# Value products in groups of four instead of two in a one-core attention and expert kernel

## The chip, the core and the metric

The kernel runs on one core of one Trainium2 chip. The metric is device time in microseconds (us) of one execution. Two runs of the kernel before took 1079.70 and 1090.65 us, median 1085.18 us.

## What is computed

A block of three residual parts on x of 2048 tokens by 128 features, in float32. The first and the last part are an expert layer: tokens are taken in groups of 32, each of 128 expert sets picks the token with its highest logit, a small two-layer network with relu is applied, and half of the result is added. The change touches only the middle part, causal attention with 16 heads of 64 features, whose keys and values come from a latent of 64 features:

```python
q = rope(split_heads(x @ wq.T))                       # 16 heads of 64
kv_latent = x @ w_kv_down.T                           # 2048 x 64
k = rope(split_heads(kv_latent @ w_k_up.T))
v = split_heads(kv_latent @ w_v_up.T)
scores = q @ k.T / 8 + causal
out = softmax(scores) @ v
x = x + merge_heads(out) @ wo.T
```

## The kernel before, in words

Five instruction streams are written out by hand: TensorE (PE), ScalarE (ACT), VectorE (DVE), GpSimd (POOL) and the DMA queue of SP. Each stream runs in its own order; semaphores hold it where another one has to be ahead. Attention goes through the heads two at a time, in 8 pairs p = 0 to 7; pairs 1 to 6 are three rounds of a loop over two pairs. A pair has four units b = 0 to 3, one for each block of 512 queries. A unit has 4b + 4 steps (4, 8, 12, 16, so 40 in a pair), one for each tile of 128 keys. "Step 2, 3" below means unit 2, step 3.

The work of one step:
- `scores` (PE, line 900): the scores of both heads, as four products for each head (three for precision and one that subtracts a bound on each row's maximum). They use half of the array's rows for each head (the records say 64\*128) and write one *duo*, two banks of PSUM.
- `exps` (ACT, line 1173): one exponential over the duo, into one of 8 slots of `probs` in SBUF. Its end frees the duo.
- POOL adds the slot to row sums (line 583); on the last four steps of a unit, which lie on the diagonal, it first zeroes what is masked (line 566).
- `pv` (PE, line 880), the value product: the latent tile times the slot, accumulated over the unit in bank 6. It uses half of the array's columns for each head (128\*64). It waits for the exponential and, on the diagonal, for POOL's mask. One step's product over 512 queries is four records; the last three steps of a unit have 384, 256 and 128 queries.

When a unit's last value product is done, ACT copies bank 6 to SBUF (`copy_out`, line 1162), behind the exponential of step 1 of the next unit. Value products of step 0 wait for that copy.

There are only three duos. Between the steps stand other tasks, which a table (`PLAN`) puts before or behind the value products of a step, and most of them need a duo too:
- `max` (PE lines 816 and 822, DVE line 1415): a rough score product for later, whose row maxima DVE reduces; the reduction frees the duo.
- `proj` and `split` (PE line 799, ACT line 1148, DVE lines 1395 to 1408): a projection to queries or keys for a later pair, turned by four copies on ACT, rotated and split in two by five operations on DVE. The last of these frees the duo.
- `outproj` (PE line 848, DVE line 1444): the output projection of the unit before, added to x by eight operations on DVE, the last of which frees the duo.
- `rowsum` (PE line 861), `shift` (PE line 834) and `colmax` need no duo.

Which duo each use takes is fixed when the program is made (`lay_out_duos`). That planner gives each use the duo that it expects to be free first, with a rough duration for each task; it puts 1.9 us on PE after each odd step (`pe += 1.9 * (t[1] % 2)`), which stands for two value products. `own_duo` makes PE wait until that duo's use before has been read.

The steps of units 2 and 3 around which the prediction turns, in PE's order (d0 to d2 are the duos, [PV] the value products):

```
2,3: scores d2, max d0, max d1, [PV], max d2, max d0    2,4: scores d1, outproj d2    2,5: scores d0, [PV], max d1
2,7: scores d1, max d0, max d2, [PV], max d1    2,8: scores d0    2,9: scores d2, proj d1, [PV], shift
2,11: scores d2, [PV]    3,0: scores d0, proj d2    3,1: scores d1, [PV]    3,2: scores d0, rowsum, outproj d1, proj d0
3,3: scores d2, max d1, proj d1, [PV], max d2    3,4: scores d0    3,5: scores d2, [PV]
3,7: scores d1, proj d0, [PV], max d2    3,8: scores d1, proj d2    3,9: scores d1, [PV]
3,15: scores d1, max d2, [PV]    next pair 0,0: scores d1, max d2, shift    0,1: scores d0, max d1, [PV]
```

The opening of attention runs unit 0 of pair 0 among other work, with scores and exponentials at its four steps and the value products of steps 0 and 1 after the last. In the last pair the tasks for a next pair fall away, and parts of the second expert layer stand between the steps of unit 3.

Of the kernel before, what the change touches and what calls it, by code (L numbers as in the profile page):

```python
# [33 lines left out]
PAIRS = H // 2  # L34
# [75 lines left out]
def in_order(b, i=None):  # L110

    for step in range(UNIT_STEPS[b]) if i is None else [i]:
        for place in range(2):
            for n, task in enumerate(TASKS[b][step][place]):
                yield (b, step, place, n), task
# [30 lines left out]
def done_here(t, b, first, last_pair):  # L146

    if t[0] in PREPARING:
        return not (last_pair and for_next(t, b))
    return not (first and b == 0)  # L150
# [135 lines left out]
def masks_until(p, b, i):  # L286
    return 32 * p + 8 * b + 2 * (i - 4 * b + 1)
# [11 lines left out]
def wait(eng, sem, value):  # L299

    if not isinstance(value, int) or value > 0:
        eng.wait_ge(sem, value)
# [23 lines left out]
def macaron_kernel(nc, x_in, wq, w_kv_down, w_k_up, w_v_up, wo, controller, f1, bias, f2,  # L326
                   rope_cos, rope_sin, tie, out):
    persistent, ffn_memory, attn_memory = ExitStack(), ExitStack(), ExitStack()
    with persistent:
# [126 lines left out]
        def after_exp(eng, p, b, i):  # L456

            at, p = step_at(b, i), counted_in(p, b)
            eng.wait_ge(duo_free[duo_of(at, p)], same_duo_before(at, p) + 1)
# [136 lines left out]
        def _(pe):  # L596
# [39 lines left out]
            def turn_xn(k, c):  # L636

                for i in range(TPC * c, TPC * c + TPC):
                    pe.wait_ge(xn_ready, NT * k + i + 1)
                    last = nc.tensor.transpose(psum[:, turn_bank(k, c), P * (i % 4):P * (i % 4) + P], xn[:, i, :],  # L640
                                               ident[:, :])
                last.then_inc(xT_mm, 1)

            def logits_of(f, c):

                pe.wait_ge(xT_ready, NC * 2 * f + c + 1)
                nc.tensor.matmul(psum[:, logit_bank(f, c), :], ctrl_sb[:, :], xnT[:, 512 * c:512 * c + 512],
                                 start=True, stop=True).then_inc(logit_mm, 1)

            def turn_choice(f, c):  # L650

                pe.wait_ge(permT_ready, NC * f + c + 1)
                if f == 0:
                    pe.wait_ge(wprep_out, 5 if c == 0 else 6 if c == 1 else 8)
                for t in range(TPC):
                    i = TPC * c + t
                    last = nc.tensor.transpose(psum[:, choice_bank(f, c), P * t:P * t + P], permT[:, P * i:P * i + P],
                                               ident[:, :])
                last.then_inc(perm_mm, 1)

            def choice_copied(f, c):
                pe.wait_ge(perm_act, 2 * (NC * f + c + 1))
                pe.wait_ge(perm_dve, 2 * (NC * f + c + 1))
# [202 lines left out]
            def pv(p, b, i):  # L866

                if i < 0:
                    b, p = (b - 1, p) if b > 0 else (NC - 1, p - 1)
                    i += UNIT_STEPS[b]  # L870
                n = STEPS * p + UNIT_START[b] + i
                diag = i - 4 * b
                q0 = 128 * max(diag, 0)
                after_exp(pe, p, b, i)
                if diag >= 0:
                    wait(pe, masked, masks_until(p, b, i))
                if i == 0:
                    wait(pe, o_ready, 4 * p + b)
                for h in range(2):
                    last = nc.tensor.matmul(psum[64 * h:64 * h + 64, 6, q0:512], latent[:, i, :],  # L880
                                            probs[:, (UNIT_START[b] + i) % SLOTS, h, q0:512],
                                            start=i == 0, stop=diag == 3, tile_position=(0, 64 * h))
                last.then_inc(pv_done, 1)

            def scores(p, odd, b, i):

                k_hi, k_lo = k_his[odd], k_los[odd]
                n = STEPS * p + UNIT_START[b] + i
                q0 = 128 * max(i - 4 * b, 0)
                cols = slice(512 * b + q0, 512 * b + 512)  # L890
                keys = slice(P * i, P * i + P)
                if i == 0:

                    pe.wait_ge(shift_ready, 2 * (4 * p + b + 1))
                duo = own_duo(step_at(b, i), counted_in(p, b))
                heads = [slice(64 * h, 64 * h + 64) for h in range(2)]

                for part, (k, q) in enumerate(((k_hi, q_hi), (k_hi, q_lo), (k_lo, q_hi), (None, shift_rows))):
                    for h, rows in enumerate(heads):
                        done = nc.tensor.matmul(psum[:, duo + h, q0:512], ones[rows, :] if k is None else k[rows, keys],  # L900
                                                q[rows, cols], start=part == 0, stop=part == 3,
                                                tile_position=(64 * h, 0))
                done.then_inc(scores_ready, 1)

            def pair_steps(p, odd, first, last_pair):
                for b in range(NC):
                    for i in range(UNIT_STEPS[b]):
                        stepped = first and b == 0
                        if not stepped:
                            scores(p, odd, b, i)  # L910
                        for at, t in in_order(b, i):
                            if at[2] == 0 and done_here(t, b, first, last_pair):
                                task(at, t, p, odd)
                        if i % 2 == 1 and not stepped:
                            pv(p, b, i - 3)
                            pv(p, b, i - 2)
                        for at, t in in_order(b, i):
                            if at[2] == 1 and done_here(t, b, first, last_pair):
                                task(at, t, p, odd)
                        if last_pair and b == NC - 1:  # L920
                            for t in EARLY.get(i, ()):
                                if t[0] == "turn":
                                    if t[1] == 0:

                                        pe.wait_ge(duo_free[2], USES[2].total)
                                    else:
                                        pe.wait_ge(xT_ready, 2 * NC + t[1])
                                    turn_xn(2, t[1])
                                elif t[0] == "logits":
                                    if t[1] > 0:  # L930
                                        pe.wait_ge(logit_sum, NC + t[1])
                                    else:
                                        pe.wait_ge(rinv_ready, ROWSUMS.total - 1)
                                        pe.wait_ge(shift_ready, 2 * SHIFTS.total)
                                    logits_of(1, t[1])
                                elif t[0] == "flip":
                                    if t[1] > 0:
                                        choice_copied(1, t[1] - 1)
                                    turn_choice(1, t[1])

            for at, t in opening():
                if t[0] == "turn":
                    if t[1] >= 2:
                        pe.wait_ge(xT_ready, NC + t[1] - 1)
                        pe.wait_ge(xT_hi_ready, t[1] - 1)
                    turn_xn(1, t[1])
                elif t[0] == "latents":
                    pe.wait_ge(xT_ready, NC + 2 * (t[1] + 1))
                    pe.wait_ge(xT_hi_ready, 3)
                    wait(pe, latent_ready, t[1])  # L950
                    latents(t[1])
                elif t[0] == "step":
                    if t[1] == 0:
                        pe.wait_ge(xT_ready, 2 * NC)
                        pe.wait_ge(xT_hi_ready, NC)
                    scores(0, 0, 0, t[1])
                    if t[1] == 3:
                        pe.wait_ge(latent_ready, 2)
                        pv(0, 0, 0)
                        pv(0, 0, 1)  # L960
                else:
                    task(at, t, -1, 1)
            pair_steps(0, 0, True, False)
# [1 line left out]
                pair_steps(2 * two + 1, 1, False, False)  # L965
                pair_steps(2 * two + 2, 0, False, False)
            pair_steps(PAIRS - 1, 1, False, True)
            pv(PAIRS, 0, -2)
            pv(PAIRS, 0, -1)

            dispatch(1, range(0, 2))
            pe.wait_ge(logit_sum, NC + 3)
# [561 lines left out]
```

## Time and profile before

| | |
|---|---|
| two runs | 1079.70 and 1090.65 us, median 1085.18 us |
| the profiled execution, its own time | 1086.68 us |
| its span, first to last instruction | 1085.0 us |
| mean granted TensorE clock | 0.943 |
| PE busy | 998.1 us, 92% |
| DVE, POOL, ACT busy | 748.3, 676.1, 569.4 us |

The span is divided as follows: the first expert layer ends and attention opens by some 129 us; pairs 1 to 6 start at 239, 348, 462, 572, 684 and 796 us; pair 7 starts at 904 us, and the second expert layer follows. In the rows below, a line of a timeline gives the start, the duration, the engine, the line of the kernel, the operation, what it writes and reads, shape and count; a bracket holds the engine's idle time before it and what ended that. Runs of the same instruction are merged. Matmuls are pipelined and the ends of their records overlap, so on PE the distance from one start to the next tells what an instruction costs.

### The profile page before, as it was taken

Reading aid. Unit: us, or ns where it says so; the run is one execution under the profiler, and the core shown is the slowest. Engines: PE = TensorE matmul, PEld = TensorE weight load, DVE = VectorE, ACT = ScalarE, POOL = GpSimd, SP = SyncE. Lnnn points to the kernel's source line nnn. Section 1 sums busy time; section 2 is a strip of 40 time slices with the busy share of each in tenths; the row PEclk is TensorE's granted clock in tenths of the full one; section 3 lists DMA queues with packets and bytes.
Section 4 is the critical chain, followed back from the end, with each engine's and each line's share of the span. In section 5 each row is a group of like instructions: output and inputs, shape, how many; then the busy total and the mean of one; then the engine's idle time right before and its main releaser. Section 6 shows DMA issues by size and latency. Waiting matters only on the chain.

```text
span 1085.0 us, 20633 instructions
## 1 busy us (share of the span) xinstructions
PE 998.1 (92%) x7614; PEld 607.2 (56%) x7614; DVE 748.3 (69%) x1257; ACT 569.4 (52%) x849; POOL 676.1 (62%) x579
## 2 busy tenths in 40 slices
PE   4886699999999999989999999999999999998868
PEld 3675455555655565465545654656465546554447
DVE  9658767667766776758676867676678676774374
ACT  6635444664476446544655366535654564445553
POOL 1001256696679666957786778668767876685700
PEclk9995789999999899999999999999999999898899
DMA  8020000000000000000000000000000000000221
GB/s 256 2 79 1 0 2 1 2 1 2 2 2 1 1 1 1 2 2 1 1 1 2 2 1 1 3 2 1 1 1 2 1 1 2 1 2 1 73 84 40
DMA packets 11520, 15.62 MB, mean 14 GB/s; under 512 B 2624, under 2 KB 7968, under 8 KB 11168
## 3 DMA queue, kind: packets, MB, share of 16 engines
q1 hardware_dynamic: 11424, 14.29, 4.4%
q8 instruction: 66, 1.08, 0.4%
q14 instruction: 30, 0.25, 0.1%
HBM read 13.24 MB, written 1.05 MB: 13 GB/s over the span
## 4 chain that ended last, share of the span: by engine, by line
PE 70%; DVE 13%; ACT 10%; issue 5%; POOL 2%; ACTq 0%; DVEq 0%; POOLq 0%
PE psum L900 22%; PE psum L880 21%; PE psum L816 8%; DVE row_max L1415 4%; PE psum L861 4%; ACT probs L1173 4%; ACT psum L1148 4%; PE psum L735 2%; PE psum L848 2%; PE psum L799 2%; PE psum L834 2%; POOL rowacc L583 1%; DVE psum L1400 1%; DVE rope_a L1395 1%; PE psum L760 1%
## 5 line engine op out<-in xcount | busy, mean ns | idle before, releaser
L583 POOL TENSOR_TENSOR rowacc<-probs,rowacc 128x1024 f32<-128x1024 f32 (+3 forms) x264 | 521.4, 1975 | 84.9 <-ACT probs L1173 61.0
L1173 ACT ACTIVATE probs<-psum 128x1024 f32<-128x1024 f32 (+1 forms) x320 | 282.5, 897 | 358.3 <-PE psum L900 352.5
L1415 DVE TENSOR_REDUCE row_max<-psum 128x2 f32<-128x1024 f32 (+2 forms) x320 | 331.5, 1062 | 152.8 <-PE psum L816 79.7
L880 PE MATMUL psum<-probs,latent 128*64 128x512 f32 (+3 forms) x1280 | 283.1, 566 | 0.6 <-POOL probs L566 0.6
L1148 ACT COPY psum<-psum 32x512 f32<-32x512 f32 x256 | 141.4, 552 | 27.8 <-PE psum L799 21.8
L583 POOL TENSOR_TENSOR rowacc<-probs 128x1024 f32<-128x1024 f32 x24 | 57.1, 2379 | 155.7 <-ACT probs L1173 155.7
L880 PEld LDWEIGHTS psum<-probs,latent 128*64 128x64 f32 x1280 | 81.7, 143 | 128.6 <-issue 116.7
L900 PE MATMUL psum<-q_hi,k_even 64*128 64x512 f32 (+3 forms) x640 | 127.8, 401 | 10.3 <-ACT probs L1173 4.1
L900 PE MATMUL psum<-q_hi,k_odd 64*128 64x512 f32 (+3 forms) x640 | 127.5, 400 | 9.1 <-issue 3.1
L900 PE MATMUL psum<-shift_rows,ones 64*128 64x512 f32 (+3 forms) x640 | 119.5, 369 | 0.0
L1395 DVE TENSOR_TENSOR rope_a<-psum,cos_sb 128x512 f32<-128x512 f32 x64 | 44.0, 688 | 70.2 <-ACT psum L1148 68.5
L900 PEld LDWEIGHTS psum<-q_hi,k_even 64*128 64x128 f32 x640 | 61.7, 189 | 45.4 <-issue 20.4
L900 PEld LDWEIGHTS psum<-q_hi,k_odd 64*128 64x128 f32 x640 | 61.3, 188 | 45.4 <-issue 24.5
L566 POOL TENSOR_SCALAR_AFFINE_SELECT probs<-probs 128x128 f32<-128x128 f32 x256 | 69.2, 294 | 23.2 <-ACT probs L1173 23.2
L816 PE MATMUL psum<-k_even,q_hi 64*128 64x512 f32 (+3 forms) x320 | 70.2, 453 | 8.9 <-DVE k_even L1408 6.2
L1444 DVE SCALAR_TENSOR_TENSOR x_sb<-psum,rinv,x_sb 128x128 f32<-128x128 f32 x256 | 72.0, 344 | 8.0 <-PE psum L848 6.4
L816 PE MATMUL psum<-k_odd,q_hi 64*128 64x512 f32 (+3 forms) x320 | 66.7, 430 | 2.7 <-DVE x_sb L1444 1.2
L900 PEld LDWEIGHTS psum<-shift_rows,ones 64*128 64x128 f32 x640 | 61.9, 189 | 10.1
L861 PEld LDWEIGHTS psum<-ones_col,rowacc 128*128 128x128 f32 x512 | 62.0, 196 | 7.2 <-issue 5.8
L861 PE MATMUL psum<-ones_col,rowacc 128*128 128x1 f32 x512 | 62.9, 253 | 0.0
L816 PEld LDWEIGHTS psum<-k_even,q_hi 64*128 64x128 f32 x320 | 32.0, 197 | 53.8 <-issue 31.9
L900 PE MATMUL psum<-q_lo,k_odd 64*128 64x512 f32 (+3 forms) x320 | 59.6, 368 | 0.0
(124 smaller groups left out, 1178.6 us busy)
## 6 DMA issues: line engine op xcount, KB each, us to landing
f_sb<-in_L_ffn_f_dram SPq DMA_DIRECT2D x2, 2048.0 KB, 9.6
x_sb<-in_L_attn_x_dram SPq DMA_DIRECT2D x4, 256.0 KB, 3.7
cos_sb<-in_rope_cos_dram SPq DMA_DIRECT2D x4, 256.0 KB, 4.7
sin_sb<-in_rope_sin_dram SPq DMA_DIRECT2D x4, 256.0 KB, 5.4
out_dram<-x_sb SPq DMA_DIRECT2D x4, 256.0 KB, 2.3
interT<-in_L_attn_wq_dram SPq DMA_DIRECT2D x1, 512.0 KB, 5.0
interT<-in_L_attn_wo_dram SPq DMA_DIRECT2D x1, 512.0 KB, 4.7
interT<-in_L_attn_w_k_up_dram SPq DMA_DIRECT2D x1, 256.0 KB, 5.8
```

The lines of the kernel that those rows point to most:

```text
L566: kept = nc.gpsimd.affine_select(out=slot[:, h, q0:q0 + P], in_=slot[:, h, q0:q0 + P], compare_op=ALU.is_ge, fill=0.0, base=0, pattern=[[1 ...
L583: nc.gpsimd.tensor_tensor(acc, slot[:, :, q0:512], before, ALU.add).then_inc(acc_done, 1)
L735: last = nc.tensor.matmul(psum[:, j % 4, 4 * G * k:4 * G * k + 4 * G], f2_sb[:, 2 * j + k, :], hidden[:, j, :, G * k:G * k + G], start=Tru ...
L816: last = nc.tensor.matmul(psum[:, bank + h, 0:n], q_hi[rows, q0:q0 + P], k_hi[rows, 512 * c:512 * c + n], start=True, stop=c < blk, tile_p ...
L861: last = nc.tensor.matmul(psum[:, 7, TPC * h + tt:TPC * h + tt + 1], rowacc[:, b % 2, h, P * tt:P * tt + P], ones_col[:, :], start=True, s ...
L880: last = nc.tensor.matmul(psum[64 * h:64 * h + 64, 6, q0:512], latent[:, i, :], probs[:, (UNIT_START[b] + i) % SLOTS, h, q0:512], start=i ...
L900: done = nc.tensor.matmul(psum[:, duo + h, q0:512], ones[rows, :] if k is None else k[rows, keys], q[rows, cols], start=part == 0, stop=pa ...
L1148: nc.scalar.copy(psum[to:to + 32, bank + 1, :], psum[of:of + 32, bank, :]).then_inc(turned_ready, 1)
L1173: nc.scalar.activation(probs[:, (UNIT_START[b] + i) % SLOTS, :, q0:512], psum[:, 2 * duo:2 * duo + 2, q0:512], ACT.Exp, scale=DH ** -0.5). ...
L1395: nc.vector.tensor_tensor(rope_a[:, kind, :], straight, cos_sb[:, cols], ALU.mult).then_inc(cos_part, 1)
L1415: nc.vector.reduce_max(row_max[:, :, tt, blk % 2, c:c + 1], psum[:, 2 * turn:2 * turn + 2, 0:n], AX_X).then_inc(duo_free[turn], 1)
L1444: added = nc.vector.scalar_tensor_tensor(out=tok, in0=psum[:, 2 * turn + h, P * tt:P * tt + P], scalar=rinv[:, TPC * h + tt:TPC * h + tt + ...
```

## The change

Value products are issued at every fourth step (1, 5, 9, 13), four at a time, for the steps five to two back. Before, two at a time were issued at every odd step, for the steps three and two back. What was issued at steps 3, 7, 11 and 15 goes into the group two steps later; after the last step of the last unit, and so at step 1 of the next unit, the group holds the four diagonal products. The opening's two products go into the first such group. `lay_out_duos`, the plan of tasks, the 8 slots and all other streams stay as they are.

```diff
@@ -911,9 +911,9 @@
-                        if i % 2 == 1 and not stepped:
-                            pv(p, b, i - 3)
-                            pv(p, b, i - 2)
+                        if i % 4 == 1 and not stepped:
+                            for ago in range(5, 1, -1):
+                                pv(p, b, i - ago)
@@ -956,8 +956,6 @@
                     if t[1] == 3:
                         pe.wait_ge(latent_ready, 2)
-                        pv(0, 0, 0)
-                        pv(0, 0, 1)
@@ -965,8 +963,8 @@
             pair_steps(PAIRS - 1, 1, False, True)
-            pv(PAIRS, 0, -2)
-            pv(PAIRS, 0, -1)
+            for ago in range(4, 0, -1):
+                pv(PAIRS, 0, -ago)
```

## Rows read from the trace of the kernel before

**Rows 1.** The page: busy time of the engines, and shares of the last chain.

```profile
PE 998.1 (92%) x7614; PEld 607.2 (56%) x7614; DVE 748.3 (69%) x1257; ACT 569.4 (52%) x849; POOL 676.1 (62%) x579
...
PE 70%; DVE 13%; ACT 10%; issue 5%; POOL 2%; ACTq 0%; DVEq 0%; POOLq 0%
```

**Rows 2.** Busy by stretch, pair 6: length; PE, PEld, DVE, ACT, POOL; clock; DMA.

```profile
795.70:904.10 108.40, 104.68 (x796) 61.51 (x794) 78.33 (x121) 59.80 (x86) 82.06 (x70) 1.00 0.00 1
```

**Rows 3.** Waits of PE in pairs 1 to 6: total, times, longest.

```profile
PE psum L900 <- ACT probs L1173: 6.0, 11, 1.1
...
PE psum L900 <- DVE row_max L1415: 0.8, 5, 0.2
```

**Rows 4.** Timeline of PE around the value products at step 2,5, pair 3.

```profile
512.90 0.39 PE L900 MATMUL psum<-q_hi,k_odd 64*128 64x512 f32 x2
513.13 0.40 PE L900 MATMUL psum<-shift_rows,ones 64*128 64x512 f32 x2
513.45 1.94 PE L880 MATMUL psum<-probs,latent 128*64 128x512 f32 x8
515.32 0.50 PE L816 MATMUL psum<-k_odd,q_hi 64*128 64x512 f32 x2
515.66 0.39 PE L900 MATMUL psum<-q_hi,k_odd 64*128 64x512 f32 x2
```

**Rows 5.** Timelines of PE and DVE, steps 2,3 and 2,4.

```profile
508.05 1.94 PE L880 MATMUL psum<-probs,latent 128*64 128x512 f32 x8
...
510.56 0.39 PE L900 MATMUL psum<-q_hi,k_odd 64*128 64x512 f32 x2
...
507.74 2.36 DVE L1415 TENSOR_REDUCE row_max<-psum 128x2 f32<-128x1024 f32 x2 [0.17 <-PE psum L816]
```

**Rows 6.** Timelines of PE and DVE, steps 3,3 and 3,4.

```profile
544.03 0.50 PE L900 MATMUL psum<-q_hi,k_odd 64*128 64x512 f32 x2 [0.29 <-DVE q_lo L1408]
...
543.29 0.69 DVE L1408 TENSOR_TENSOR q_lo<-psum,q_hi 128x512 fp32r<-128x512 f32 x1
```

**Rows 7.** Timelines of PE and DVE, steps 2,7 to 2,9.

```profile
522.73 0.50 PE L799 MATMUL psum<-xT_hi,w_hi 128*128 128x512 f32 x1
...
519.76 0.95 DVE L1415 TENSOR_REDUCE row_max<-psum 128x2 f32<-128x768 f32 x1
521.19 1.23 DVE L1415 TENSOR_REDUCE row_max<-psum 128x2 f32<-128x1024 f32 x1 [0.49 <-PE psum L816]
```

**Rows 8.** Timelines of PE and ACT, steps 2,11 and 3,0.

```profile
527.14 1.72 PE L880 MATMUL psum<-probs,latent 128*64 128x512 f32 x8
528.80 0.49 PE L900 MATMUL psum<-q_hi,k_odd 64*128 64x512 f32 x2
...
527.42 0.60 ACT L1173 ACTIVATE probs<-psum 128x512 f32<-128x512 f32 x1
```

**Rows 9.** Timelines of PE and ACT, steps 3,7 to 3,9.

```profile
555.77 0.50 PE L900 MATMUL psum<-q_hi,k_odd 64*128 64x512 f32 x2 [0.22 <-ACT probs L1173]
...
551.57 2.29 ACT L1148 COPY psum<-psum 32x512 f32<-32x512 f32 x4
554.70 1.02 ACT L1173 ACTIVATE probs<-psum 128x1024 f32<-128x1024 f32 x1 [0.84 <-PE psum L900]
```

**Rows 10.** Timelines of PE and ACT, step 3,15 and step 0,0 of the next pair.

```profile
572.46 0.50 PE L900 MATMUL psum<-q_hi,k_even 64*128 64x512 f32 x2
...
570.80 0.38 ACT L1173 ACTIVATE probs<-psum 128x256 f32<-128x256 f32 x1
```

**Rows 11.** Timeline of PE, steps 1,1 and 1,2.

```profile
480.23 0.87 PE L880 MATMUL psum<-probs,latent 128*64 128x256 f32 x8
482.19 0.50 PE L900 MATMUL psum<-q_hi,k_odd 64*128 64x512 f32 x2 [1.09 <-ACT probs L1173]
```

**Rows 12.** Busy time by stretch in step 0,3, pair 3 (columns as in rows 2).

```profile
467.45:470.86 3.41, 3.41 (x28) 2.50 (x26) 2.14 (x3) 0.54 (x2) 3.24 (x6) 1.00 0.03 5
470.86:474.27 3.41, 3.41 (x26) 2.15 (x22) 1.53 (x2) 0.00 (x0) 1.86 (x4) 0.50 0.00 0
```

## The prediction

> **What bounds the kernel now.** I read the page first: PE is busy for 92% of the span and holds 70% of the chain that ended last [rows 1]. A busy share is only an average, so I went to the stage that the change touches, by stretches: pair 6, at full clock, takes 108.40 us, and PE is busy for 104.68 of them, against 82.06 for POOL, 78.33 for DVE and 59.80 for ACT [rows 2]. Then the waits of PE, which are eight groups over the six pairs from 6.0 us down to 0.8 [rows 3]: even eight times 6.0 would be 8 us a pair. So PE goes nearly without a stop, through an order in which each wait for another engine has been filled with PE work. The value products are the largest such filler: 20 groups of two in a pair, which need nothing but exponentials of long before. What matters is therefore less what the products cost than what they cover. For that I went through the timelines of pair 3 step by step, and for each use of a duo behind the products of steps 3, 7, 11 and 15 I asked when the use before it was read out: the distance is the slack that PE has there.
>
> **What is removed: changes of the array's division.** Score products start 0.23 us apart (512.90 to 513.13), the first value product 0.32 after the last score product, and the first product behind the group holds PE for 0.34 instead of 0.23 [rows 4]. So each group of value products costs some 0.1 us going in and 0.1 coming out, beside its own 1.87. Groups go from 160 to 80: 80 times 0.2 is 16 us at most, if PE can use them; two neighbours that are projections lose half of theirs.
>
> The Trainium skill has a rule for this place (TensorEngine Tiling (Array Packing), Key Properties): a change of the tiling mode drains the array. The trace agrees in kind, at the 0.1 us of rows 4; taken alone the rule says that fewer changes are faster, which is the first rival below.
>
> **What is moved: 1.87 us of cover.** The work of the value products stays the same, 8 records of 0.234 us each for two full steps [rows 4], or 1.66 for a diagonal pair of 512 and 384 queries (527.14 to 528.80) [rows 8]. But at steps 3, 7, 11 and 15 they go from between the uses of duos to behind the next two steps. The use that follows can then start earlier only by its slack; the products are paid in full two steps later, where all three duos have long been read and nothing needs cover. The net of a place is the moved 1.87 or 1.66 us less what the tightest use behind can gain, and the saved array changes are inside that: where a wait decides, they are worth nothing. The places, with pair 3's rows:
>
> - Step 2,3 to 2,5. The scores of 2,4 start at 510.56 on d1, whose maximum is the second of two reductions that run without a break from 507.74 to 510.10 [rows 5]. Both were issued ahead of the moved products, so they end no earlier: gain 0.46, net 1.87 - 0.46 = +1.41.
> - Step 3,3 to 3,5. The scores of 3,4 wait, even now, for the split of a projection, which ends at 543.98; they start at 544.03 [rows 6]. The projection stands in step 3,2, ahead of the moved products: gain 0.05, net +1.82.
> - Step 2,7 to 2,9. The projection at 522.73 needs the reduction that ends at 522.42. DVE was free for it from 520.71 (519.76 + 0.95), 0.48 before it began [rows 7]. Gain 0.31 + 0.48 = 0.79, net +1.08.
> - Step 2,11 to 3,1. The scores of 3,0 at 528.80 need the exponential that ends at 528.02 (527.42 + 0.60) [rows 8], held on ACT behind other work: gain 0.78, net 1.66 - 0.78 = +0.88.
> - Step 3,7 to 3,9. The scores of 3,9 at 555.77 use the duo of 3,8, whose exponential runs from 554.70. ACT is free after the copies of a projection, at 553.86 [rows 9]: gain 0.84 and the 0.05 from its end to 555.77, net +0.98.
> - Step 3,15 to 0,1. The scores of 0,0 at 572.46 use the duo of 3,15, whose exponential ends at 571.18 [rows 10]: gain 1.28, net 1.66 - 1.28 = +0.38.
>
> These six make 6.55 us a pair. The other four places (0,3; 1,3; 1,7; 3,11) have more PE work without a duo behind them, or two uses in a row on different duos. Each lies between the array's 0.2 saved and the whole moved 1.66 or 1.87 lost. In one of them something is gained besides: at 1,2 PE stands for 1.09 us because ACT is held by copies, behind value products of only 256 and 128 queries [rows 11]; a group of four covers that. I take +0.9 at 1,3 (its step 1,5 has five maxima for DVE in a row, at 1.2 us each [rows 7]), -0.9 at 0,3, and 0.2 and 0.3 at the other two: 0.5 together, bounds -1.9 to +7.
>
> Sum of a pair: 6.55 + 0.5 = 7.05. Seven pairs have all or nearly all of it: 49 us. Pair 7 has no projections, and no maxima in unit 3; from 1,7, 2,3, 2,7 and 2,11 I take 3 us, and 1 for unit 3, where steps alternate between two duos. In all +53 us.
>
> **What costs nothing.** The exponentials find their slots: PE cannot issue the scores of the step that would reuse one before the group that reads it, as they stand behind it in the same stream. The diagonal products come later than before, so POOL's masks are further ahead of them. The copy of bank 6 on ACT now waits for four products instead of two, up to 1.66 us longer [rows 8]; queued behind it is the exponential of step 2, whose scores stand behind the same group and take four times 0.23 more [rows 4], so the copy is out of the way by then, or nearly. SP's late load waits for the last value product, which stays where it was. If one of these covers failed, it would cost up to 1.66 us for a unit, 32 units, hence the upper part of the range.
>
> The sum is made on the profiled execution: 1085.0 of span, 1086.68 in all, 1.5 above the median. 1085.2 + 53 gives **1138 us** as a median.
>
> **Rivals.**
> - *The cover was not needed.* If the uses behind the moved products find their duos free, or ACT and DVE move forward by as much, only the array changes and the wait of 1.09 are left: 16 + 7 times 1.09 = 24 at most, some 16 likely, 1069 us, within 2%. It decides where slack is over 1.87 us. For it: PE hardly waits now [rows 3]. Against it: slacks of 0.46 and 0.05 on work issued ahead of the moved products [rows 5, 6]. Chance 0.07.
> - *Half of it.* With a larger group in front, ACT and DVE begin each stretch with nothing left to do, and reductions that I hold fixed begin earlier, since the uses in front of them do. If that gives back half: 1112 us. For it, 0.48 idle on DVE before one reduction [rows 7]; against it, the two back to back at 507.74 [rows 5]. Chance 0.17.
> - *The clock falls too.* In step 0,3 the granted clock is 1.00 up to 470.86 and then 0.50 (1.2 GHz) for 3.41 us, though PE is busy throughout; ahead of that it ran the row sums [rows 12]. Such a stretch costs up to half of 3.41, 1.7 us. New stops of PE of 1 to 2 us in each pair could bring more: two a pair are 16 times 1.7 = 27 at most, 1138 + 24 = 1162 us. For it: it falls in one pair and not in another that runs the same instructions [rows 2, 12]. Against it: PE stands 1.09 us at 1,2 before the record goes on [rows 11] without a fall there that the rows show. Chance 0.15. The Trainium skill (TensorE: Matmul & The Clock Gate, A second HAM failure mode: psum-queue depth-cycling) tells of a kernel in which small idle gaps between groups of matmuls, from cycling through PSUM banks, made the clock swing between its levels; no row here shows that cause by itself.
> - *Nothing happens* because the moved cover and the saved changes cancel: 1085 us, chance 0.05.
>
> **How the numbers follow.** Forecast 0.56 (1125 to 1152); the rivals have 0.07, 0.17, 0.15 and 0.05. The range reaches to the half case below and the clock case above: 1110 to 1166. 2%, about what a measurement of this kernel can tell from no change, is 22 us: 1063 to 1107. Slower: all of the forecast, the clock case and three quarters of the half case, 0.56 + 0.15 + 0.13 = 0.84. Within: 0.04 of the half case, 0.05, and most of the first rival, 0.13. Faster: 0.03.
>
> **What would show it.** In the changed profile: PE's waits in pairs 1 to 6 several times as long in total, mostly on row maxima (L1415), splits (L1408) and exponentials (L1173), ahead of L900, L816 and L799 in the steps listed; pairs of some 115 us; busy time of ACT, DVE and POOL unchanged; 80 groups of value products, the full ones about 3.74 us long, with no wait ahead of them. The prediction would be wrong if pairs take 108 us or less, or if PE reaches the scores of 2,4 and of 3,4 without a wait.

## The result, and the profile after

The changed kernel takes 1157.08 us (two runs, 1154.91 and 1159.24) against 1085.18: 71.9 us more, a ratio of 1.0669 with a 95% interval of 1.0613 to 1.0724. The prediction said 1138, 1110 to 1166, slower; the time lies inside the range, 5 us above the likeliest case's own 1125 to 1152 and on the side of the clock rival's 1162.

The page of the changed kernel, the same two lines as in [rows 1]:

```profile
PE 1023.0 (88%) x7614; PEld 633.9 (55%) x7614; DVE 746.0 (64%) x1257; ACT 573.1 (50%) x849; POOL 676.5 (58%) x579
...
PE 65%; DVE 15%; ACT 11%; issue 7%; POOL 2%; ACTq 0%; DVEq 0%; POOLq 0%
```

DVE, ACT and POOL work as long as before within 1%, in the same instructions. PE's share of the last chain fell from 70 to 65%, those of DVE, ACT and "issue" rose: the end is now set more by waiting. PE's busy time rose by 25 us, though it does the same work.

Busy time by stretch, for pair 6 (it answers to [rows 2]) and for pairs 1 to 6 together; the columns are those of rows 2. First the changed kernel:

```profile
849.74:966.65 116.91, 107.25 (x792) 63.91 (x793) 78.27 (x122) 60.36 (x86) 82.19 (x70) 0.97 0.00 1
247.14:966.65 719.51, 659.50 (x4752) 395.59 (x4753) 468.79 (x727) 362.54 (x516) 492.83 (x415) 0.94 0.00 1
```

and the same six pairs in the kernel before:

```profile
239.27:904.07 664.80, 641.44 (x4755) 376.08 (x4753) 470.30 (x727) 359.14 (x516) 492.58 (x414) 0.98 0.01 1
```

The six pairs take 54.7 us more, 9.1 each, and the mean granted clock fell from 0.98 to 0.94. The clock has two levels in the records, 1.00 and 0.50. Before, the trace has nine stretches of 3.41 us at 0.50 in these pairs, 30.7 us; after, the time at 0.50 is that of 25 such stretches, 85.3 us.

The waits of PE in these six pairs of the changed kernel (total, times, longest), the five longest of nine groups:

```profile
PE psum L900 <- ACT probs L1171: 16.5, 23, 1.3
PE psum L900 <- DVE q_lo L1406: 11.9, 6, 2.2
PE psum L816 <- ACT probs L1171: 11.4, 36, 0.6
PE psum L900 <- DVE row_max L1413: 6.8, 22, 0.6
PE psum L900 <- issue: 6.1, 2, 3.1
```

All nine make 58.9 us; before, the eight groups of the same pairs made 20.7 (the lines of the kernel after are two lower behind the change, so L1171 is L1173 of [rows 3]; the 6.0 us there come from a stretch that begins late in pair 0, and in these six pairs it is 5.7). So 38 us of the 55 are waits of PE, for the readers that the prediction named: exponentials, row maxima and splits.

Two places show what happened. Step 2,3 to 2,5, timeline of PE and below it DVE, which answer to [rows 5]:

```profile
536.80 0.93 PE L816 MATMUL psum<-k_odd,q_hi 64*128 64x512 f32 x4
537.95 0.39 PE L816 MATMUL psum<-k_odd,q_hi 64*128 64x256 f32 x2 [0.22 <-ACT probs L1171]
...
538.61 0.49 PE L816 MATMUL psum<-k_odd,q_hi 64*128 64x512 f32 x2 [0.18 <-DVE row_max L1413]
539.75 0.50 PE L900 MATMUL psum<-q_hi,k_odd 64*128 64x512 f32 x2 [0.64 <-DVE row_max L1413]
...
542.70 3.65 PE L880 MATMUL psum<-probs,latent 128*64 128x512 f32 x16
546.28 0.50 PE L816 MATMUL psum<-k_odd,q_hi 64*128 64x512 f32 x2
...
537.33 4.08 DVE L1413 TENSOR_REDUCE row_max<-psum 128x2 f32<-128x1024 f32 x4 [0.16 <-PE psum L816]
```

Where the two value products stood, behind the two maxima at 536.80, PE now has three waits in a row, each for a duo. DVE reduces four maxima without a break, and the scores of 2,4 start as soon as the second of them ends, where they had started 0.46 us after it [rows 5]. Then, at 542.70, the group of four is paid in full, 3.58 us to the next start, with nothing to cover.

Step 3,3 to 3,5, which answers to [rows 6], with the last operation of the split on DVE:

```profile
573.83 0.39 PE L816 MATMUL psum<-k_even,q_hi 64*128 64x256 f32 x2
574.06 0.26 PE L822 MATMUL psum<-half_causal,half_ident 64*128 64x128 bf16 x4
576.45 0.49 PE L900 MATMUL psum<-q_hi,k_odd 64*128 64x512 f32 x2 [2.13 <-DVE q_lo L1406]
...
577.32 0.63 PE L900 MATMUL psum<-shift_rows,ones 64*128 64x512 f32 x2
...
579.58 4.12 PE L880 MATMUL psum<-probs,latent 128*64 128x512 f32 x16
583.64 0.51 PE L900 MATMUL psum<-q_hi,k_odd 64*128 64x512 f32 x2
...
575.71 0.69 DVE L1406 TENSOR_TENSOR q_lo<-psum,q_hi 128x512 fp32r<-128x512 f32 x1
```

Busy time by stretch around it:

```profile
573.75:577.16 3.41, 1.26 (x13) 0.93 (x14) 3.15 (x6) 2.24 (x5) 2.35 (x1) 1.00 0.00 0
577.16:580.57 3.41, 3.41 (x18) 1.76 (x16) 3.12 (x5) 1.90 (x2) 1.48 (x1) 0.50 0.00 0
```

PE stands for 2.13 us, where it had stood for 0.29. And right behind that the granted clock is 0.50 for 3.41 us: the scores run 0.43 us apart instead of 0.23, and the group takes 4.06 (579.58 to 583.64) instead of 3.58. In each of pairs 1 to 6 the scores of 3,4 meet such a stretch. The wait is 2.1 to 2.2 us in five of them, and 1.2 in pair 2, where the clock had fallen ahead of it.

### The profile page after: what moved, and what is told of

The parts are those of the page before. It is cut to its first block, busy times and chain, and to the rows that moved or that the text cites. A ratio compares the mean times of both kernels' runs of the same rounds, so it can differ in the third digit from the quotient of the medians.

```text
span 1157.4 us, 20639 instructions
## 1 busy us (share of the span) xinstructions
PE 1023.0 (88%) x7614; PEld 633.9 (55%) x7614; DVE 746.0 (64%) x1257; ACT 573.1 (50%) x849; POOL 676.5 (58%) x579
## 3 DMA queue, kind: packets, MB, share of 16 engines
q8 instruction: 66, 1.08, 0.4%
## 4 chain that ended last, share of the span: by engine, by line
PE 65%; DVE 15%; ACT 11%; issue 7%; POOL 2%; ACTq 0%; DVEq 0%; POOLq 0%
PE psum L880 20%; PE psum L900 20%; PE psum L816 6%; DVE row_max L1413 5%; ACT probs L1171 5%; PE psum L861 4%; ACT psum L1146 3%; PE psum L848 3%; PE psum L799 2%; PE psum L735 2%; POOL rowacc L583 2%; PE psum L834 2%; DVE psum L1398 2%; DVE rope_a L1393 1%; DVE psum L1395 1%
## 5 line engine op out<-in xcount | busy, mean ns | idle before, releaser
L1171 ACT ACTIVATE probs<-psum 128x1024 f32<-128x1024 f32 (+1 forms) x320 | 282.4, 897 | 382.3 <-PE psum L900 379.1
L880 PE MATMUL psum<-probs,latent 128*64 128x512 f32 (+3 forms) x1280 | 266.0, 559 | 0.0
L880 PEld LDWEIGHTS psum<-probs,latent 128*64 128x64 f32 x1280 | 88.5, 144 | 157.5 <-issue 137.9
L900 PE MATMUL psum<-q_hi,k_odd 64*128 64x512 f32 (+3 forms) x640 | 135.1, 423 | 27.1 <-ACT probs L1171 9.9
L900 PE MATMUL psum<-q_hi,k_even 64*128 64x512 f32 (+3 forms) x640 | 133.7, 419 | 25.4 <-ACT probs L1171 11.8
L900 PE MATMUL psum<-shift_rows,ones 64*128 64x512 f32 (+3 forms) x640 | 125.4, 387 | 0.0
L900 PEld LDWEIGHTS psum<-q_hi,k_odd 64*128 64x128 f32 x640 | 65.4, 199 | 59.5 <-issue 22.3
L900 PEld LDWEIGHTS psum<-q_hi,k_even 64*128 64x128 f32 x640 | 64.6, 197 | 57.0 <-issue 15.5
L816 PE MATMUL psum<-k_even,q_hi 64*128 64x512 f32 (+3 forms) x320 | 68.9, 449 | 16.7 <-DVE k_even L1406 7.9
L1442 DVE SCALAR_TENSOR_TENSOR x_sb<-psum,rinv,x_sb 128x128 f32<-128x128 f32 x256 | 71.9, 344 | 16.4 <-PE psum L848 15.2
L900 PEld LDWEIGHTS psum<-shift_rows,ones 64*128 64x128 f32 x640 | 66.1, 201 | 11.2
L900 PE MATMUL psum<-q_lo,k_odd 64*128 64x512 f32 (+3 forms) x320 | 63.2, 389 | 0.0
L900 PE MATMUL psum<-q_lo,k_even 64*128 64x512 f32 (+3 forms) x320 | 62.6, 386 | 0.0
```

The source lines that it names most:

```text
L816: last = nc.tensor.matmul(psum[:, bank + h, 0:n], q_hi[rows, q0:q0 + P], k_hi[rows, 512 * c:512 * c + n], start=True, stop=c < blk, tile_p ...
L1171: nc.scalar.activation(probs[:, (UNIT_START[b] + i) % SLOTS, :, q0:512], psum[:, 2 * duo:2 * duo + 2, q0:512], ACT.Exp, scale=DH ** -0.5). ...
L1442: added = nc.vector.scalar_tensor_tensor(out=tok, in0=psum[:, 2 * turn + h, P * tt:P * tt + P], scalar=rinv[:, TPC * h + tt:TPC * h + tt + ...
```

## The experiments

Every comparison is with the kernel before on the same chip, whose medians were 1083.04, 1084.32 and 1086.22 us in the three sets of runs; the changed kernel's own 1157.08 was taken beside 1085.18, so a run is best set against it by the ratios, 1.0669 (1.0613 to 1.0724) being the changed kernel's. Where a stretch "from the group at 3,1 to the group at 3,5" is given, it runs from the first product of PE behind the one group to the first behind the other. Regrouping at 3,3 alone and at 0,3 alone make the change at one place only, "All but 3,3" at all but one. Their edit is a list of the steps whose two products wait for the next group:

```diff
+HELD = [(3, 3)]
...
-                        if i % 2 == 1 and not stepped:
-                            pv(p, b, i - 3)
-                            pv(p, b, i - 2)
+                        if i % 2 == 1 and not stepped and (b, i) not in HELD:
+                            late = ((b, i - 2) if i > 1 else ((b - 1) % NC, UNIT_STEPS[b - 1] - 1)) in HELD
+                            for ago in range(5 if late else 3, 1, -1):
+                                pv(p, b, i - ago)
```

**Regrouping at 3,3 alone** (`HELD` as above).

> The kernel before with one place changed: the two products of step 3,3 go to 3,5, which issues four. Lost cover alone (the forecast): the stretch from 3,1 to 3,5 is 1.8 us longer in each of 8 pairs but the last, some 13 us in all, 1098. Lost cover and the clock: the stretch is 3.1 us longer, as the changed kernel's shortest ones are (18.28 against 15.18), and shows a half-clock stretch after the wait in 3,4: some 22 us, 1107. If the loss of the whole change is made of many places that feed each other: under 8 us.

1100.57 us, ratio 1.0143 (1.0097 to 1.0190): 17.5 us slower, between the two figures, and the total alone does not tell them apart. The trace does. The stretch from the group at 3,1 to the group at 3,5 is 19.2 to 19.8 us in pairs 1 to 6 against 15.2 in the pairs before that ran at full clock, so 4 us, more than either figure for the stretch. PE in pair 4:

```profile
665.14 0.26 PE L823 MATMUL psum<-half_causal,half_ident 64*128 64x128 bf16 x4
667.57 0.80 PE L901 MATMUL psum<-q_hi,k_even 64*128 64x512 f32 x2 [2.17 <-DVE q_lo L1410]
668.16 0.63 PE L901 MATMUL psum<-q_lo,k_even 64*128 64x512 f32 x2
```

The wait is the same 2.17 us, and the scores behind it run at half clock from the first one on. The sum over the kernel is smaller than six or seven times 4 us: two of the six stretches were slower already before (16.5 us), and pair 7, where the profile shows no such wait at 3,4, took 6 us less in this execution, with 13.7 us at half clock instead of 27.2.

**All but 3,3.** The first line of the edit above is now

```diff
+HELD = [(0, 3), (1, 3), (1, 7), (2, 3), (2, 7), (2, 11), (3, 7), (3, 11), (3, 15)]
```

with the opening and the end as in the changed kernel.

> The changed kernel with one place put back: step 3,3 issues its two products again, 3,5 only two. Lost cover alone: 13 us back, 1144. Lost cover and the clock: 22 us back, 1135, and no half-clock stretch right after 3,4. If the places feed each other, less than 8 us back.

1130.96 us, ratio 1.0426 (1.0379 to 1.0473): 26 us less than the changed kernel, more than either figure. The stretch 3,1 to 3,5 takes 15.0 us in four of pairs 1 to 6, and 15.0 to 16.2 in all. One of the ten places carries a quarter of the loss when it is changed alone (17.5 of 71.9 us), and a third when it alone is put back (26).

**Filler at 3,3.** The changed kernel, and PE work put into the wait that needs nothing and gives nothing (two value products of 512 queries into bank 7, free there):

```diff
+                        if (b, i) == (3, 3) and not last_pair:
+                            pe.wait_ge(rinv_ready, ROWSUMS((3, 2, 0, 0), p) + 1)
+                            for k in range(2):
+                                for h in range(2):
+                                    nc.tensor.matmul(psum[64 * h:64 * h + 64, 7, :], latent[:, k, :],
+                                                     probs[:, (UNIT_START[b] + k - 4) % SLOTS, h, :],
+                                                     start=True, stop=True, tile_position=(0, 64 * h))
```

> The changed kernel with two more value products of 512 queries (1.87 us of PE work whose result goes nowhere) at step 3,3 of pairs 0 to 6, where the moved ones had stood; the moved ones stay at 3,5. Lost cover: PE stands 2.1 us in that place anyway, so 13 us of added work cost nothing: 1157, within 4. Lost cover and the clock: the filler also keeps the granted clock from falling in 3,4, so the kernel gets faster by some 1.3 us a pair: 1145 to 1150. If PE were bound by its work: 1157 + 13 = 1170.

1145.96 us (1138.04 to 1148.06), ratio 1.0543 (1.0488 to 1.0598): with the added work the kernel is 11 us faster than the changed one, and the intervals of the two ratios do not touch. PE, pair 4 (the filler is L921):

```profile
685.82 1.94 PE L921 MATMUL psum<-probs,latent 128*64 128x512 f32 x8
687.68 0.39 PE L816 MATMUL psum<-k_odd,q_hi 64*128 64x256 f32 x2
...
688.52 0.49 PE L900 MATMUL psum<-q_hi,k_even 64*128 64x512 f32 x2 [0.34 <-DVE q_lo L1413]
...
690.57 3.65 PE L880 MATMUL psum<-probs,latent 128*64 128x512 f32 x16
694.15 0.50 PE L900 MATMUL psum<-q_hi,k_even 64*128 64x512 f32 x2
```

Busy time by stretch over it:

```profile
687.40:690.80 3.40, 3.06 (x26) 1.92 (x26) 3.26 (x6) 1.84 (x4) 0.88 (x1) 1.00 0.00 0
690.80:694.20 3.40, 3.40 (x18) 0.91 (x14) 1.65 (x3) 0.91 (x1) 3.20 (x2) 1.00 0.00 0
```

The wait is down to 0.34 us, the clock stays at 1.00, the group takes 3.58 us again, and the stretch from 3,1 to 3,5 takes 16.75 us in this pair instead of 20.3. In none of pairs 0 to 6 does the clock fall in the wait or right behind it any more. So PE's own work is free in this place, and its absence costs twice: the standing, and the half clock behind it.

The total must not be read as this place's gain, though the figures are alike. In the two profiled executions the place is 11.4 us shorter over pairs 1 to 6 (104.6 against 116.0), but the six pairs together only 3.7 (715.9 against 719.5): half-clock stretches came up elsewhere, above all in 0,3, where four of the six pairs had one or two and two had before. The rest of the total's gain lies mostly in pair 7, which has no filler (5.3 us, with 24 us at half clock instead of 38).

**The control: the same filler at 3,11**, a place where the changed kernel lost almost nothing:

```diff
-                        if (b, i) == (3, 3) and not last_pair:
+                        if (b, i) == (3, 11) and not last_pair:
```

> The control to the filler: the same two added value products in pairs 0 to 6, at step 3,11, where the changed kernel's stretch is only 0.13 us longer than before and PE waits little. Cover theory: added work is paid for where PE does not stand, 7 times 1.2 to 1.87 = 8 to 13 us over 1157: 1165 to 1170. If fillers help anywhere, because busy work holds the clock: below 1155.

1171.60 us (1163.34 to 1179.10), ratio 1.0774 (1.0728 to 1.0820): 14.5 us over the changed kernel, 11 by the ratios. PE, pair 4:

```profile
729.34 1.94 PE L921 MATMUL psum<-probs,latent 128*64 128x512 f32 x8
731.21 0.50 PE L816 MATMUL psum<-k_odd,q_hi 64*128 64x512 f32 x2
731.54 0.40 PE L900 MATMUL psum<-q_hi,k_even 64*128 64x512 f32 x2
```

There is no wait behind it that it could have filled; the stretch from 3,9 to 3,13 grew from 9.1 to 10.7 us in each of pairs 1 to 6. Of the two places tried, filler helps where PE stands and is paid for where it does not.

**Regrouping at 0,3 alone**, where the prediction took a gain of 0.9 us a pair:

```diff
+HELD = [(0, 3)]
...
-                        pv(0, 0, 0)
-                        pv(0, 0, 1)
```

with the rest of the edit as at 3,3; the opening's two products go to the first group.

> The kernel before with one place changed: the two products of step 0,3 go to 1,1 (and the opening's two with them). This is the one place where the changed kernel's stretch is shorter than before (13.31 against 14.35). Cover theory: 1.04 us less in each of 6 to 7 pairs, 7 us faster, 1078, since the wait of 1.09 us at 1,2 is covered and two changes of the array are saved. Array changes alone: 0.2 us a pair, under 2 us, not to be told from nothing. If any later group costs by itself: slower.

1074.06 us against 1083.04, ratio 0.9904 (0.9869 to 0.9939): 9 us faster than the kernel before, less than the 2% that the prediction took as the least to be told, but with 1 outside the interval. PE at the group of step 1,1 in pair 4, which answers to [rows 11]:

```profile
579.99 2.38 PE L881 MATMUL psum<-probs,latent 128*64 128x512 f32 x16
582.29 0.50 PE L901 MATMUL psum<-q_hi,k_even 64*128 64x512 f32 x2
```

The wait of 1.09 us at 1,2 is gone; the larger group covers the copies on ACT. Where no half clock falls in it, the stretch from 0,1 to 1,1 takes 13.3 us instead of 14.35, as was expected.

**One value product at each step**, to price a group (320 groups in place of 160):

```diff
-                        if i % 2 == 1 and not stepped:
-                            pv(p, b, i - 3)
-                            pv(p, b, i - 2)
+                        if not stepped:
+                            pv(p, b, i - 2)
```

> The kernel before with one value product at every step (that of two steps back) in place of two at every odd one: 320 groups in place of 160, the cover cut finer. If each group costs 0.2 us of array changes, as read from the rows: 158 more groups, +32 us, less at most the 20 us that PE now waits in the pairs: 1095 to 1115. If the changes of the array cost nothing that counts: 1065 to 1085.

1165.79 us, ratio 1.0758 (1.0720 to 1.0795): 81 us slower, outside both expectations. A part of it is the price of a group. PE, around a group of one:

```profile
535.97 0.40 PE L816 MATMUL psum<-k_odd,q_hi 64*128 64x512 f32 x2
536.29 1.08 PE L880 MATMUL psum<-probs,latent 128*64 128x512 f32 x4
537.30 0.49 PE L900 MATMUL psum<-q_hi,k_odd 64*128 64x512 f32 x2
```

4 records take 1.01 us to the next start; 8 take 1.87 [rows 4]; 16 take 3.58 (above). A record is (3.58 - 1.87) / 8 = 0.214 us, and each group has 0.16 on top, beside the 0.09 going in and the 0.11 coming out: 0.36 us for a group, not 0.2. 160 groups more are 58 us. The rest was not taken apart, and two things can hold it: half the cover in each old place (PE waits up to 1.8 us for a split here), and the clock, as the time at half clock in the whole execution grew from 125 to 173 us.

**Duos dealt out anew** (in the planner, for the changed kernel):

```diff
-                    pe += 1.9 * (t[1] % 2)
+                    pe += 3.8 * (t[1] % 4 == 1) if rounds > 1 else 1.9 * (t[1] % 2)
```

> The changed kernel with the duos dealt out anew: the planner puts 3.8 us on PE at steps 1, 5, 9 and 13 in place of 1.9 at each odd step, so 27 of 92 uses take another duo. If the waits come from duos that were dealt for the old places: 15 to 30 us back, 1127 to 1142, with fewer waits ahead of L900 and L816. If they come from the readers (reductions back to back on DVE, exponentials behind copies on ACT) whatever the duo: within 5 us of 1157.

1171.31 us (1158.08 to 1175.52), ratio 1.0736: no better than the changed kernel. In pairs 1 to 6 the waits of PE for exponentials fell from 29 to 22 us, and those for splits rose from 12 to 22. So dealing the duos out for the new places moved the waits and did not take them away; that no assignment would help isn't shown by one.

**PE's loop written out**, three kernels: the changed one, the regrouping at 0,3, and the kernel before.

```diff
-            with pe.Fori(0, PAIRS // 2 - 1) as two:
+            for two in range(PAIRS // 2 - 1):
```

> The changed kernel with PE's loop over pairs 1 to 6 written out. PE's own wait at the loop's two inner turns (ended by nothing that the profile shows) is up to 3.1 us each in the changed kernel and up to 1.6 before. If the loop's turn is what PE waits for, once no products stand queued behind the last step: the two waits go, 6 us and more back, 1148 to 1151. If the wait is another one (a semaphore that the profile does not tell): 1157, within 3.

> The regrouping at step 0,3 alone, with PE's loop over pairs written out as well. If the turn of PE's loop costs the 1.6 to 3.4 us that the profile shows at each of two places: 4 to 7 us under the 1074 of the regrouping alone, 1067 to 1070. If not, 1074, within 3.

> The kernel before with PE's loop written out, to tell how much of the loop's turn the change brought. The profile shows 1.6 and 1.5 us of PE idle at its two inner turns: 3 us less, 1080 to 1082, so that some 4 of the 7.5 us are the change's. If writing it out does as much as in the changed kernel: 1077, and none of it is the change's.

The changed kernel went to 1149.59 (ratio 1.0598, 1.0566 to 1.0631), 7.5 us less, though the intervals of the two ratios overlap. The regrouping at 0,3 went to a ratio of 0.9902 (0.9874 to 0.9929), the same as without, and the kernel before to 0.9985 (0.9960 to 1.0010), no difference. The wait itself is plain. PE at the first scores of pair 3, in the changed kernel:

```profile
488.63 0.80 PE L900 MATMUL psum<-q_hi,k_odd 64*128 64x512 f32 x2 [3.11 <-issue]
```

and with the loop written out:

```profile
485.17 0.50 PE L900 MATMUL psum<-q_hi,k_odd 64*128 64x512 f32 x2 [0.46 <-ACT probs L1171]
```

Before, two value products stood last in the loop, and the wait was shorter:

```profile
462.44 0.50 PE L900 MATMUL psum<-q_hi,k_odd 64*128 64x512 f32 x2 [1.57 <-issue]
```

In the changed kernel half clock goes with it besides: the record at 488.63 takes 0.80 us, the same one in the two other lines 0.50. The Trainium skill (Runtime: NRT & Kernel Launch, Instruction fetch mechanics) says that a taken branch to instructions not at hand stalls an engine until they are fetched; the trace agrees in that the wait has no releaser and is gone without the loop. At its own place, from the group at 3,13 to that at the next 0,1, the loop written out gives back 7.6 us over pairs 1 to 6 of the changed kernel (61.3 to 53.7) and 2.4 of the kernel before (54.2 to 51.8). The six pairs of the changed kernel together gained only 2.9 us, so its worth in the whole time stays open.

**Filler at 3,3 and loop written out together**, both edits as above.

> The changed kernel with the filler at 3,3 and PE's loop written out. If the standing at 3,4 with its fall of the clock (11 us back by the filler) and the turn of the loop (7.5 us back) are separate causes, they add up: 1157 - 18.5 = 1138.5, between 1134 and 1143. If the two gains are one, for instance where half-clock stretches happen to fall: 1146 to 1150.

1143.22 us, ratio 1.0536 (1.0499 to 1.0574), against 1.0543 for the filler alone. In the total the two gains do not add: by the ratio, the loop is worth nothing that can be measured with the filler in. At their places they do: 3,1 to 3,5 is 105.5 us over pairs 1 to 6 (116.0 in the changed kernel) and 3,13 to 0,1 is 53.7 (61.3), 18 us together, but the six pairs are only 4.1 us shorter. In 0,3 five of them now have half clock, one for 10.6 us. So where half-clock stretches fall differs from run to run, and a total of this kernel cannot be taken apart to a few us; the stretches can. What makes the clock fall in 0,3, where PE does not stand [rows 12], stays open.

## Why the prediction was right in sign and short in size

- *What is moved is cover*: shown. The waits appeared where the rows had told slack of 0.05 to 1.28 us. Work put back into the wait at 3,3 costs nothing there, and the same work at 3,11 is paid for. The same change made only at 0,3, where the cover was not needed and a wait stood behind the products, is a gain.
- *The nets by place.* The shortest of pairs 1 to 6 in the changed kernel less the shortest before, from the group ahead of the place to the one behind it, beside the forecast:

| moved products | forecast, us | measured, us |
|---|---|---|
| 2,3 | +1.41 | +1.21 |
| 2,7 | +1.08 | +0.89 |
| 2,11 | +0.88 | +0.77 |
| 3,7 | +0.98 | +0.90 |
| 3,15 | +0.38 | +0.34 |
| 3,3 | +1.82 | +3.10 |
| 0,3 / 1,3 / 1,7 / 3,11 | -0.9 / +0.9 / +0.2 / +0.3 | -1.04 / +0.43 / +0.13 / +0.15 |

  Slack read from the trace of before gave five of the six worked places within 0.2 us, and a little too much each time. The products were taken as paid again in full, 1.87 us; a group of four is 3.58, so the second two cost 1.71. The difference is the fixed 0.16 us of a group, which "the saved array changes are worth nothing" had left out.
- *The array changes*: price too low, 0.36 us instead of 0.2 a group. The 0.16 us lie at a group's ends: inside it two records take 0.43 us, the first two 0.48 and the last two 0.53. The Trainium skill's rule (TensorEngine Tiling (Array Packing), Key Properties) that a change of the tiling mode drains the array fits this place. The step's conclusion held: the nets of the table already contain the saving, and where PE then waits it is not seen.
- *The sum* is where the prediction fell short. 7.05 us a pair was forecast, and the table has 6.88; the six pairs took 9.1 more. The step that failed is the choice of the clock as a rival with a chance of 0.15 instead of a term of the sum. At 3,3 every pair pays for half clock, and the filler takes it away: without it the place costs 16.75 - 15.18 = 1.57 us, about what was forecast. With 1.57 in place of 3.10 the table has 5.35 a pair, 32 us in six, so moved cover came out about a quarter below its forecast. Of the 54.7 measured, 22.6 are left. The longer turns of the loop hold 3.0 of them (PE waits 6.1 us there, 3.1 before). For the rest there is the half clock: its time grew by 54.6 us, 16 stretches of 3.41 us. The stretch from 2,1 to 2,5, 12.04 us in three pairs and 13.63 in the other three, prices one at 1.59; 16 of them are 25 us, an estimate, against the 19.6 that are left.
- *The clock's mechanism.* The rival looked for its trace at 1,2, where PE stood 1.09 us with no fall. The new wait at 3,3, of 2.1 to 2.2 us, has one that begins in it or right behind it in five of pairs 1 to 6 (in pair 2 the clock fell ahead of it), and in each of pairs 0 to 6 of the kernel that regroups at 3,3 alone. The rival's condition, new stops of PE in each pair, came about at 3,3, and its count of two stretches a pair was a little low (16 more in six pairs).
- *Pair 7* took 10.5 us more, from its first scores to its last value product, instead of 4. One wait is the early part of the second expert layer, at 3,12, where the products of 3,11 had stood: 4.43 us for normalized tokens, 1.31 before. This was left out of the prediction. The stretch from 3,9 to 3,13 of pair 7 is 16.7 to 17.0 us in all six profiles that regroup every place, 12.7 before. Much of the rest goes with the clock: 37.5 us at half clock instead of 27.2, some 5 us at the price above, an estimate.
- *The cover was not needed* and *Nothing happens*: fell with the result. *Half of it*: fell, as five of the six nets came within 0.2 us of slack read with the readers held fixed. *What costs nothing* (slots, masks, the copy of bank 6): no wait for any of them is in the list of PE's waits. ACT waits longer for the group ahead of the copy, 36.9 us in the whole execution instead of 6.0.

## What to carry to other kernels

Work that waits for nothing is worth most as cover: before it is gathered into larger groups, read for each place how long ago the buffer of the next use was freed, and count as lost what that slack does not reach. Regroup only where it is reached, or where a wait stands behind the group: one such place here gave 1% (1074 us against 1083), as good as any version tried, and all ten together cost 6.7%. A new stop of TensorE can cost twice, itself and the half clock behind it, so look at the granted clock behind each wait that a change adds. And where half-clock stretches differ from run to run, price a place by its own stretch over all pairs, not by the total.

## What the runs showed of the hardware that was not expected

Value products that use half of the array's columns, among score products that use half of its rows, cost 0.36 us for each group beside 0.214 for each record of 512. PE standing for 2.1 to 2.2 us at one place went with 3.41 or 6.83 us at half clock, begun in the stop or right behind it, in five of six pairs of the changed kernel and in seven of seven with that place alone regrouped; two useless products there took that half clock away in all seven pairs and made the place 11.4 us shorter over six. It is no rule for every stop: in "All but 3,3" PE stands 2.9 us at one turn of the loop, and the clock does not fall there.
